# Two 3x3 convolutions with group norm: wide and narrow 32-row matmuls issued alternately instead of in runs

### Which function is being tuned?

```python
def _gn(v, G=4, eps=1e-5):
    B_, C_, H_, W_ = v.shape
    g = v.reshape(B_, G, C_ // G, H_, W_)
    m = jnp.mean(g, axis=(2, 3, 4), keepdims=True)
    s = jnp.var(g, axis=(2, 3, 4), keepdims=True)
    return ((g - m) / jnp.sqrt(s + eps)).reshape(v.shape)

x = x + conv3x3(_gn(x), L0_conv_weight) + L0_conv_bias
x = x + conv3x3(_gn(x), L1_conv_weight) + L1_conv_bias
```

### Which lines change?

Before, one function issues the 16 wide calls of a step and another its 32 narrow calls. After it, each function issues one call, and convolve loops over both: in the first part of a step units 0 and 1 of the image are wide and units 2 and 3 narrow (for even steps; the other way round for odd ones), in the second part they swap; within a part every wide call is followed by two narrow ones. The calls, their weights, their inputs and their outputs are the same, 48 in a step; only the order differs, and with it which calls carry the start and stop marks of the accumulation.

```diff
--- before.py
+++ after.py
@@ -768,50 +768,40 @@
             def quadrant(half, side):
                 return slice(64 * half + 32 * side, 64 * half + 32 * side + 32)
 
-            def to_both(t, layer, rows, start):
-                w = W0 * layer
-                for dt in range(2):
-                    for a in range(UNITS):
-                        side = (a + layer) % 2
-                        q = quadrant(a // 2, side)
-                        for half in range(HALVES):
-                            moving = rows[dt][q, a % 2 + 2 * half, :, 0:DUOS]
-                            last = nc.tensor.matmul(acc[t % 2][64 * half:64 * half + 64, a, :],
-                                                    w_conv[q, w + 64 * dt:w + 64 * dt + 64], moving,
-                                                    start=start and dt == 0, stop=not start and dt == 1,
-                                                    skip_group_check=True)
-                return last
-
-            def to_one(t, layer, rows, start):
-                w = W0 * layer + 128
-                for dt in range(2):
-                    for du in range(2):
-                        z = w + 32 * (2 * dt + du)
-                        for a in range(UNITS):
-                            side = (a + 1 - layer) % 2
-                            q = quadrant(a // 2, side)
+            def to_both(t, layer, rows, dt, a, half, start, stop):
+                z = W0 * layer + 64 * dt
+                q = quadrant(a // 2, (a + layer) % 2)
+                return nc.tensor.matmul(acc[t % 2][64 * half:64 * half + 64, a, :], w_conv[q, z:z + 64],
+                                        rows[dt][q, a % 2 + 2 * half, :, 0:DUOS], start=start, stop=stop,
+                                        skip_group_check=True)
+
+            def to_one(t, layer, rows, dt, du, a, half, start, stop):
+                z = W0 * layer + 128 + 32 * (2 * dt + du)
+                q = quadrant(a // 2, (a + 1 - layer) % 2)
+                row = rows[dt][q, a % 2 + 2 * half]
+                to = acc[t % 2][quadrant(half, (a + du) % 2), a, :]
+                if layer == 0 and du == 0:
+                    to = to.rearrange("p (f u) -> p f u", f=PAIR)[:, :, 1:DUOS]
+                    moving = row[:, :, 0:DUOS - 1]
+                elif layer == 0:
+                    moving = row[:, :, 0:DUOS]
+                else:
+                    moving = row[:, :, du:du + DUOS]
+                return nc.tensor.matmul(to, w_conv[q, z:z + 32], moving, start=start, stop=stop,
+                                        skip_group_check=True)
+
+            def convolve(t, layer, rows):
+                for part in range(2):
+                    wide = 2 * ((t + part) % 2)
+                    narrow = 2 - wide
+                    for dt in range(2):
+                        start, stop = part == 0 and dt == 0, part == 1 and dt == 1
+                        for n in range(2):
                             for half in range(HALVES):
-                                e = quadrant(half, (a + du) % 2)
-                                row = rows[dt][q, a % 2 + 2 * half]
-                                to = acc[t % 2][e, a, :]
-                                if layer == 0 and du == 0:
-                                    to = to.rearrange("p (f u) -> p f u", f=PAIR)[:, :, 1:DUOS]
-                                    moving = row[:, :, 0:DUOS - 1]
-                                elif layer == 0:
-                                    moving = row[:, :, 0:DUOS]
-                                else:
-                                    moving = row[:, :, du:du + DUOS]
-                                last = nc.tensor.matmul(to, w_conv[q, z:z + 32], moving, start=start and dt == 0,
-                                                        stop=not start and dt == 1, skip_group_check=True)
-                return last
-
-            def convolve(t, layer, rows):
-                if t % 2 == 0:
-                    to_both(t, layer, rows, True)
-                    to_one(t, layer, rows, False).then_inc(conv_done, 1)
-                else:
-                    to_one(t, layer, rows, True)
-                    to_both(t, layer, rows, False).then_inc(conv_done, 1)
+                                to_both(t, layer, rows, dt, wide + n, half, start, stop)
+                                for du in range(2):
+                                    last = to_one(t, layer, rows, dt, du, narrow + n, half, start, stop)
+                last.then_inc(conv_done, 1)
 
             def convolve_strip(t):
                 to = acc[t % 2][:, 0, 0:UNITS * PAIR * YROWS].rearrange("p (a n) -> p a n", a=UNITS)
```

### What did one profiled run look like?

One profiled execution on the slowest core, in us unless ns is written; L12 is line 12 of the kernel. 1 busy time (PEld: TensorE's weight loads), 2 busy tenths in 40 slices (PEclk: granted clock), 3 DMA queues, 4 the chain that ended last, 5 costly groups with the idle time before them and its releaser, 6 DMA issues.

```text
span 2610.0 us, 105265 instructions
## 1 busy us (share of the span) xinstructions
PE 2321.9 (89%) x50176; PEld 976.1 (37%) x50176; DVE 1386.6 (53%) x2499; ACT 1045.8 (40%) x593; POOL 63.0 (2%) x309
## 2 busy tenths in 40 slices
PE   0398899989989899998999989899899989989898
PEld 0143333334434333343433434334343434434343
DVE  7779424873258642695318843288434883235500
ACT  0144343444434444344344434444343443434444
POOL 0000000000000000000000000000000000000000
PEclk9999899999999999999999989999999999999999
DMA  9594799929999299983999659994799928993285
GB/s 399 219 364 161 288 422 424 413 99 371 423 423 378 101 400 423 421 331 132 414 422 419 262 201 423 423 422 178 289 423 424 417 109 353 423 417 153 76 353 238
DMA packets 117358, 850.20 MB, mean 326 GB/s; under 512 B 13248, under 2 KB 13504, under 8 KB 14656
## 3 DMA queue, kind: packets, MB, share of 16 engines
q1 hardware_dynamic: 68976, 498.53, 47.2%
q10 hardware_dynamic: 47952, 344.92, 31.9%
HBM read 499.17 MB, written 344.23 MB: 323 GB/s over the span
## 4 chain that ended last, share of the span: by engine, by line
PE 81%; DVE 11%; issue 3%; DMA 3%; ACT 2%; ACTq 0%; POOL 0%; SPq 0%; DVEq 0%
PE acc L804 44%; PE acc L779 37%; DVE y_stats L566 4%; DVE s_stats L545 2%; DVE y_stats L545 2%; ACT slots L459 2%; DMA slots<-x 1%; DMA out<-slots 1%; DMA bias_in<-b 1%; DMA slots<-layer_out 1%; PE acc L755 0%; PE acc L735 0%; DVE y_agg L642 0%; DMA layer_out<-slots 0%; DVE minus_var L605 0%
## 5 line engine op out<-in xcount | busy, mean ns | idle before, releaser
L459 ACT ACTIVATE slots<-acc,out_bias 128x2048 f32<-128x2048 f32 (+1 forms) x544 | 1026.7, 1892 | 1393.8 <-PE acc L779 721.2
L804 PE MATMUL acc<-slots,w_conv 32*32 32x512 f32 (+1 forms) x33280 | 1269.3, 604 | 58.0 <-issue 53.5
L779 PE MATMUL acc<-slots,w_conv 32*64 32x512 f32 x16640 | 1061.3, 609 | 48.9 <-issue 26.3
L804 PEld LDWEIGHTS acc<-slots,w_conv 32*32 32x32 f32 x33280 | 584.5, 103 | 723.5 <-issue 573.9
L566 DVE BATCH_NORM_STATS2 y_stats<-slots 128x6 f32<-128x510 f32 x1056 | 647.6, 678 | 196.8 <-ACT slots L459 196.4
L779 PEld LDWEIGHTS acc<-slots,w_conv 32*64 32x64 f32 x16640 | 367.0, 133 | 702.4 <-issue 672.1
L545 DVE BATCH_NORM_STATS2 y_stats<-slots 128x6 f32<-128x512 f32 x516 | 316.6, 679 | 576.4 <-DMA slots<-x 576.4
L545 DVE BATCH_NORM_STATS2 s_stats<-slots 128x6 f32<-128x512 f32 x508 | 311.4, 677 | 25.1 <-DMA slots<-x 25.1
L735 PE MATMUL acc<-moments,const_t 128*128 128x2 f32 x32 | 8.0, 319 | 117.9 <-DVE moments L599 61.4
L422 POOL COPY slots<-edge_t 128x16 f32<-128x16 f32 x264 | 44.4, 207 | 1317.5 <-DMA slots<-layer_out 1029.7
L443 ACT ACTIVATE root<-minus_var 128x1 f32<-128x1 f32 x16 | 3.2, 203 | 149.0 <-DVE minus_var L605 146.1
(11 more groups left out here) (57 smaller groups left out, 143.0 us busy)
## 6 DMA issues: line engine op xcount, KB each, us to landing
slots<-x SPq DMA_DIRECT2D x399, 1024.0 KB, 14.6
out<-slots ACTq DMA_DIRECT2D x256, 1024.0 KB, 12.3
layer_out<-slots ACTq DMA_DIRECT2D x72, 1028.0 KB, 15.8
slots<-layer_out SPq DMA_DIRECT2D x72, 1028.0 KB, 11.3
x_strip<-strips SPq DMA_DIRECT2D x8, 528.0 KB, 29.0
const_t<-consts ACTq DMA_DIRECT2D x1, 365.5 KB, 3.4
w_base<-w ACTq DMA_DIRECT2D x1, 160.0 KB, 7.5
w_base<-w ACTq DMA_DIRECT2D x1, 128.0 KB, 9.9
```

What stands on the lines that cost most here:

```text
L459: return nc.scalar.activation(to, source, ACT.Identity, bias=out_bias[:, bias:bias + 1], scale=1.0)
L779: last = nc.tensor.matmul(acc[t % 2][64 * half:64 * half + 64, a, :], w_conv[q, w + 64 * dt:w + 64 * dt + 64], moving, start=start and dt ...
L804: last = nc.tensor.matmul(to, w_conv[q, z:z + 32], moving, start=start and dt == 0, stop=not start and dt == 1, skip_group_check=True)
```

### What were the times without the change?

| | |
|---|---|
| time, median of 3 runs | 2622.62 us (2611.39 to 2626.26) |
| profiled execution: its time / its span | 2611.78 us / 2610.0 us |
| PE (matmul) busy | 2321.9 us, 89%, 50176 instructions |
| PEld (weight load) busy | 976.1 us, 37%, 50176 instructions |
| DVE busy | 1386.6 us, 53% |
| ACT busy | 1045.8 us, 40% |
| granted TensorE clock, mean | 0.974 |
| DMA | 850.20 MB, mean 326 GB/s |

### Faster or slower?

| | before | after |
|---|---|---|
| time, median | 2622.35 us | 31368.36 us (31368.22 to 31368.4) |
| profiled execution: time / span | 2611.78 / 2610.0 us | 31368.33 / 31366.5 us |
| PE busy | 2321.9 us, 89% | 31159.6 us, 99% |
| instructions | 105265 | 105265 |

The changed kernel is slower by a ratio of 12.00, 95% interval 11.97 to 12.04. It executes the same number of instructions.

A forecast was written before the change was run, and what follows sets the result against it. The prediction took TensorE to bound the kernel, emptying at every shape change: 520 steps x 32 groups x 0.96 us = 15,970 us, plus about 300 us off TensorE, given as 16,250 us, range 14,800 to 18,500.

The forecast's parts named there:

- That the whole array empties, in the kernel before already: At each tile-shape change in the convolutions, all of TensorE's array drains; read from load gaps of 0.81 and 0.84 us.
- That only the tiles underneath wait: Rival for the convolution calls: unchanged tiles need no wait, loads hide under passes, about 2,480 us; faster was given 0.11.
- That DMA and VectorE leave the path: Across the kernel, waits for DMA and VectorE, part of the 19% of the chain off TensorE, vanish.
- The rest of the span: Time off TensorE at the start and in statistics between layers, forecast to stay at about 300 us.
- 0.96 us for a group: Alternating convolution steps: each lone group costs two passes, 0.86 us, plus about half the margin; 32 groups in each step.
- the array is not full there: In the two convolution lines, where TensorE sets the time, the array was said not to be full; no size.
- a lower clock with a mostly empty array: Upward risk for TensorE in the changed kernel, named without its own time; slower overall was given 0.88.
- the margin: Time from first wide load to first narrow one, 3.62 us, beyond eight rounds of 0.43 us: put at 0.20 us.

### Why the direction was right and the time came out at almost twice the forecast

**The cause.** The array empties whenever the tile shape changes between 32x64 and 32x32, and the change raised the number of shape changes from one to 32 in a step. That leaves one wide or two narrow calls (a group) in the array at a time, two of its 16 tiles of 32x32; and with the array so empty TensorE ran at 1.2 GHz, the lower of its two levels, throughout. The trace of the changed kernel records no clock; its level is read from the time of a group, 1.87 us, which is that of the same groups at a recorded granted clock of 0.50 when only one step in 13 alternates. 520 steps x 32 groups x 1.87 us = 31,117 us of the 31,366 us of the span. With the same alternating order but wide calls split into narrow ones, so that the shape never changes, the kernel took 3084.99 us: the order by itself is not the cause.

**That the whole array empties, in the kernel before already: right.** The prediction read it from the 0.81 and 0.84 us in which no load of the other shape started. In the changed kernel every group begins behind such a gap. With runs of four wide and eight narrow calls, on half the tiles, a group took about as long (1.90 us), and the kernel took 8156.44 us: the time goes by the number of shape changes and not of calls. The Trainium skill, TensorEngine Tiling (Array Packing), Key Properties, states that changing the tiling mode drains the engine; these gaps agree.

**That only the tiles underneath wait: this rival, 2,480 us, did not happen.** Within each half of a step the wide calls use other rows of the array than the narrow ones, so no tile there changes its shape, and each group still waited for the one ahead of it.

**That DMA and VectorE leave the path: right.** TensorE holds 99% of the chain of waits. The rest of the span was put at 300 us and came to 250 us.

**0.96 us for a group: this is the step that failed.** The figure came from passes of 0.43 us, the distance between rounds of weight loads that the kernel before shows inside its long runs. The prediction says that the array is not full there, but a round of eight wide loads covers all 16 tiles; the price was thus taken from a full array and used for one with two tiles at work. With one step in 13 made to alternate, six groups at the start of one such step took 0.99 us each at a granted clock of 1.00; then the clock fell to 0.50 and the groups took 1.87 us. No step of that trace had more than seven fast groups. If the clock had stayed up, 520 x 32 x 0.99 + 250 = 16,720 us by this estimate, within the range that was given, so the size of a group at the full clock was right to 3%. The lower clock adds the other 14,600 us. The prediction named a lower clock with a mostly empty array as a risk but gave it no term, and ended its range at 18,500 us. That two of 16 tiles would be at work was known from the diff. (The terms of its sum make 16,270 us and not 16,250, and the margin is 0.18 us and not 0.20 with passes of 0.43; neither matters beside the clock.)

The lower level needs no shape change: with narrow calls only, in an order that keeps few tiles at work (about 3.5 passes at a time on average), the rounds were 0.85 us apart as well and the kernel took 16,568.62 us. And shape changes alone do not bring it: with four of them in a step, but every run filling all 16 tiles, the gaps at a change stayed at 0.81 and 0.84 us, the mean granted clock was 0.976 and the kernel took 2650.77 us, 1.5% more than before. The Trainium skill, TensorE: Matmul & The Clock Gate, Part 1, states that "the default state is throttled, and activity releases the throttle"; the kernel before, whose first rounds were 0.85 us apart and later ones 0.43 us, agrees. In the changed kernel it was not released, though PE was busy for 99% of the span.

**What the profile before had to show for it.** The slow price stood in its trace. Between 106 and 109 us, at the start of the first step, rounds were 0.85 us apart and the gap at the change of shape was 1.61 us, the gap ahead of the narrow calls of the changed kernel. With passes of 0.85 us, and so about 1.92 us for a group, the same sum gives about 32,200 us (an estimate) beside the 16,250 us, and the open question would have been which of the two prices a nearly empty array gets.

### What carries over to other kernels?

Order tiled matmuls so that each run of one tile shape fills all tiles of the array, and count shape changes with the calls between them: here four changes in a step instead of one cost 1.5% with full runs, eight with half of the tiles made the kernel 3.1 times as long, and 32 with two tiles in use 12 times. Whoever prices a sparse order must price it at both clock levels, by rows taken at each. "PE busy 99%" says only that some matmul is in flight; the distance between rounds of weight loads told here how fast a pass was, and the instructions between two gaps how full the array was.

### What did the runs show of the hardware?

- TensorE's clock goes down under a PE that is busy without a pause: 5.90 of 5.90 us busy at a granted clock of 1.00, then 37.30 of 37.30 us busy at 0.50. With runs of four wide and eight narrow calls, half of the tiles, PE was busy 97% of the span and the gaps at the changes were the long ones (1.61 to 1.66 us) from beginning to end.
- Each of the three kernels here whose passes were slow throughout (31,368, 16,569 and 8,156 us) has no line of granted clock on its page and shows 1.00 in the clock column. So does the start of the kernel before (105 to 111.5 us, rounds 0.85 us apart). The distance between rounds, 0.43 or 0.85 us for these fp32 passes of 512 columns, told the level where the column did not.
- The time from one change of shape to the next hardly depends on how many calls lie between them, as long as each tile gets one call: at the lower level 1.87 us for one or two calls and 1.90 us for four or eight; at the higher one 0.99 us for one or two, 1.04 us for eight wide and 1.13 us for 16 narrow.
- With wide calls split into narrow ones, the kernel has a wait of TensorE on itself between calls of different rows of the array that write one PSUM bank; in the changed kernel a change of shape stood there. The wait left the loads idle for about 1.0 us in each step (522.8 us in 520 times), a change of shape in the kernel before 0.81 to 0.84 us. No run shows what happens without the wait.
